# An attention and gated-recurrence block on eight cores: 20 of 39 filler products of steps 4 to 6 taken out

## What was changed

The filler stays at fewer places. In steps 4 and 5 it stays in front of row scores 0, 1, 5, 6 and 7 and score products 0 and 4, 7 places in place of 13. In step 6 it stays in front of the five score products alone, and the eight empty row-score places issue nothing. In all 19 fillers of 384 columns are left of 39. Nothing else changes, and the fillers of the last step stay.

```diff
                 def A(i):
-                    if s >= 4:
+                    if s in (4, 5) and i not in (2, 3, 4):
                         keep_clock_late(384)
                     if has(s + 2):
...
                 def scores_of(i):
-                    if s >= 4:
+                    if s == 6 or s >= 4 and i in (0, 4):
                         keep_clock_late(384)
                     if has(s):
                         scores(s, i)
```

## What the kernel has to compute

```python
h = layernorm(x) * (1 + ca) + sa                 # x: (8, 512, 128) float32
c_kv = h @ W_dkv.T
q = (h @ W_dq.T @ W_uq.T).reshape(B, T, 16, 8)
q_lat = einsum('bqhd,hdl->bhql', q, k_eff)       # k_eff from the weights alone
attn = softmax(causal(einsum('bhql,bkl->bhqk', q_lat, c_kv) / sqrt(8)))
y = einsum('bhqk,bkl->bhql', attn, c_kv) ...     # back to 128 columns with v_eff
x = x + ga * y
h = layernorm(x) * (1 + cb) + sb
for xt in h:                                     # 8 recurrent steps, one for each sequence
    f, i = sigmoid(xt @ wf.T + c @ uf.T + bf), sigmoid(xt @ wi.T + c @ ui.T + bi)
    c = f * c + i * tanh(xt @ wc.T + c @ uc.T + bc)
x = x + gb * tanh(h @ wo.T + c @ uo.T + bo)
```

## The kernel as it stood

| what | value |
|---|---|
| time, median of 3 runs | 135.21 us (135.12 to 135.77) |
| the profiled execution: time, span | 134.67 us, 132.8 us |
| spans of the 8 cores | 130.6 to 132.8 us |
| PE / DVE / ACT / POOL busy | 86% / 65% / 46% / 38% |
| PE in the chain that ended last | 56% |
| PE busy, 85.2 to 94.3 us (step 4) | 8.70 of 9.10 us, granted clock 1.00 |
| PE busy, 94.3 to 103.4 us (step 5) | 9.10 of 9.10 us, granted clock 1.00 |
| PE busy, 103.4 to 111.0 us (step 6) | 7.51 of 7.60 us, granted clock 1.00 |
| DVE busy in the same stretches | 7.42, 5.76 and 3.89 us |

### Its profile

The page is one execution under the profiler, slowest core; times in us unless marked ns, Lnnn a source line. Parts: engine busy times, 40 slices in busy tenths (PEclk is TensorE's granted clock), DMA queues, the critical chain, the costliest instruction groups (busy, mean ns, idle before and its releaser), DMA issues.

```text
span 132.8 us, 3270 instructions; the slowest of 8 cores (130.6 to 132.8 us)
## 1 busy us (share of the span) xinstructions
PE 114.8 (86%) x1210; PEld 90.6 (68%) x1210; DVE 86.8 (65%) x337; ACT 60.7 (46%) x132; POOL 50.2 (38%) x47
## 2 busy tenths in 40 slices
PE   6668888599987889899799799989999996999950
PEld 2147475396756659589479579878789795998630
DVE  6737629516899696985986995795956434075533
ACT  2200253244333775855956756544462734643230
POOL 8395265590866638494494070220000001010100
PEclk9999999958999999999999999999999999999995
DMA  3995028985976795644734354090000000000002
GB/s 78 222 318 194 2 87 222 230 252 133 251 202 140 236 221 177 149 97 158 174 65 160 114 128 162 9 230 10 0 2 5 2 10 0 0 5 0 5 0 81
DMA packets 8145, 15.04 MB, mean 113 GB/s; under 512 B 896, under 2 KB 1600, under 8 KB 8128
## 3 DMA queue, kind: packets, MB, share of 16 engines
q1 hardware_dynamic: 7552, 13.27, 36.3%
q10 hardware_dynamic: 576, 1.55, 4.6%
HBM read 10.30 MB, written 4.46 MB: 111 GB/s over the span
## 4 chain that ended last, share of the span: by engine, by line
PE 56%; DVE 22%; issue 9%; DMA 5%; ACT 4%; POOL 1%; POOLq 0%; SPq 0%; ACTq 0%; DVEq 0%
PE psM L750 20%; PE psB L750 12%; PE psY L750 8%; PE psA L750 7%; DMA W<-w 5%; DVE psA L548 4%; PE psG L750 2%; PE psG L897 2%; DVE xn L627 2%; ACT hT L351 2%; DVE stat L520 2%; DVE Qn L537 2%; PE psM L760 2%; DVE gsign L635 1%; PE psG L859 1%
## 5 line engine op out<-in xcount | busy, mean ns | idle before, releaser
L548 DVE CUSTOM_DVE_ANT_0 psA<-psA,causal_a 128x256 f32<-128x256 f32 x64 | 35.4, 568 | 17.6 <-PE psA L750 17.1
L391 ACT ACTIVATE P<-psB 128x512 f32<-128x512 f32 x40 | 23.8, 596 | 19.0 <-PE psB L750 18.9
L750 PE MATMUL psA<-Kst,Qst 96*128 96x256 f32 x64 | 26.3, 433 | 2.6 <-DVE bm L548 2.5
L750 PE MATMUL psB<-Qst,Kst 98*128 98x256 f32 (+3 forms) x128 | 24.4, 303 | 0.0
L750 PEld LDWEIGHTS psB<-Qst,Kst 98*128 98x128 f32 x128 | 18.8, 192 | 2.3 <-issue 1.7
L294 POOL TENSOR_TENSOR Qst<-Qn,W 96x1024 fp32r<-96x1024 f32 x8 | 15.1, 1890 | 9.6 <-PE psB L750 6.4
L302 POOL TENSOR_TENSOR rstd<-varp,expo 128x1 f32<-128x1 f32 (+1 forms) x5 | 2.8, 568 | 40.0 <-DVE varp L594 40.0
L750 PEld LDWEIGHTS psA<-Kst,Qst 96*128 96x128 f32 x64 | 12.3, 196 | 6.0 <-DVE bm L548 5.1
L272 POOL TENSOR_TENSOR rstd<-varp,expo 128x4 f32<-128x4 f32 x8 | 8.1, 1012 | 16.7 <-DVE varp L527 16.5
L750 PE MATMUL psM<-share 128*128 128x384 bf16 (+2 forms) x46 | 13.9, 330 | 0.0
L750 PE MATMUL psY<-share 128*128 128x256 bf16 (+1 forms) x38 | 11.8, 383 | 1.0 <-POOL share L267 1.0
(11 more groups left out here) (132 smaller groups left out, 188.2 us busy)
## 6 DMA issues: line engine op xcount, KB each, us to landing
Kst<-scratch SPq DMA_DIRECT2D x24, 256.0 KB, 4.2
scratch<-Kn SPq DMA_DIRECT2D x8, 512.0 KB, 3.8
X<-xk SPq DMA_DIRECT2D x8, 256.0 KB, 5.0
W<-w ACTq DMA_DIRECT2D x1, 768.0 KB, 10.1
W<-w ACTq DMA_DIRECT2D x1, 384.0 KB, 6.3
XO<-xo SPq DMA_DIRECT2D x1, 256.0 KB, 5.5
out<-XO SPq DMA_DIRECT2D x2, 128.0 KB, 1.8
W<-w ACTq DMA_DIRECT2D x1, 199.0 KB, 4.7
```

Source lines behind the costliest of these rows:

```text
L391: act.activation(P[b % 2][:, i], psB[:, (B_ITEMS * b + i) % 2], ACT.Exp, scale=SCALE)\
L548: dve.tensor_tensor_reduce(o, o, causal_a[:, 512 - n:512], 1.0, LOWEST, ALU.add, ALU.max, bm[:, b % 2, i:i + 1]).then_inc(S["a_reduced"], 1)
L750: return pe.matmul(o, l, r, start=start, stop=stop)
```

## Measured

New time over old: 0.9949, so faster.

Over 20 runs each, the changed kernel takes 133.96 us (133.53 to 135.23) and the kernel before 134.66 us (133.48 to 135.77). The ratio is 0.9949, 95% interval 0.9931 to 0.9968: 0.7 us less, where 1.6 us were forecast. The 135.21 us that the forecast started from was the median of three runs and 0.55 us high. In a later repeat the ratio was 0.9957 (0.9928 to 0.9987).

What follows compares the result with a forecast made beforehand. The prediction took TensorE, busy nearly all the time at full clock, to carry the chain through steps 4 to 6, with VectorE limiting parts. Gains of 0.5 + 0.6 + 0.5 = 1.6 us from 135.21 us gave 133.6 us, between 132.8 and 134.6.

Steps and rivals of the forecast that it cites:

- A filler on the chain costs 0.16 us: TensorE, steps 4 to 6: each filler costs 0.16 us of the chain, so 20 are 3.2 us at most, not all free.
- Step 4: 0.5 us from three fillers: Fillers in front of row score 2, score product 2 and row score 3 lie on the chain: 3 x 0.16 = 0.5 us.
- Four fillers behind that only turn into waits for VectorE: Fillers taken between 91.2 and 96.4 us, up to step 5's row score 2: VectorE works without a pause, so no gain.
- Step 5: 0.64 us less perhaps 0.05 us: Four fillers behind row score 2 are worth 0.64 us, less perhaps 0.05 us of waiting for the gates' inputs.
- Step 6: nothing for the two fillers ahead of the turn of the maxima: Two fillers ahead of that turn bring nothing, three behind it 0.48 us, the last three lie where the chain is VectorE's.
- All of 1.6 us is carried to the end: The summed gain of steps 4 to 6, 1.6 us, reaches the kernel's end, as the last step hangs on y's turn.
- The way to the other side: TensorE idles half a microsecond longer ahead of the last step, clock falls, products take twice as long: about 138 us; slower 0.07.

## Review

### Why the prediction was half right

The main cause of the measured 0.7 us: the change shortened the chain by 1.29 us in every core, and TensorE's granted clock, which now fell where it had held, gave about half of it back. With fillers put only into waits of the changed kernel, where they lengthen nothing, the clock held there in all eight cores of the profiled execution, and the gain was 1.37 us (ratio 0.9898, interval 0.9847 to 0.9948), the full 1.29 us of the chain within the noise. Over all cores and executions the mean span was then 1.31 us shorter than before (standard error 0.15 us), where that of the changed kernel, run again, was 0.53 us shorter (0.08 us). The same fillers in the kernel before brought 0.1 us (0.9989, 0.9956 to 1.0022), so they mend what the change caused.

The changed kernel took 133.96 us, near the 133.6 us of the forecast, and that is in part luck. The forecast gain of 1.6 us was 0.9 us too large, and the start of 135.21 us was 0.55 us too high, which hid more than half of it. The forecast gave 0.82 to a gain of over 0.5%; the ratio of 0.9949 lies just beyond that line, its interval (0.9931 to 0.9968) on both sides of it, and the 0.9957 of the changed kernel run again falls short of it.

- **A filler on the chain costs 0.16 us, and 3.2 us is the most.** Right in price: most fillers have 0.16 us of the chain before the change, some 0.18 us. The traces also bear out that most of it can't be had.
- **Step 4: 0.5 us from three fillers, up to VectorE's reduction of row score 3.** Right in size, not in place. From the gates' state product to the turn of y (the product that transposes it) it is 3.11 us, was 3.60 us, but four fillers fewer stand there. Up to the reduction of row score 3, with three fillers fewer, only 0.31 us was won (3.19 us, was 3.50 us).
- **Four fillers behind that only turn into waits for VectorE.** Right for step 5, where the two row scores still start 0.05 to 0.06 us behind the end of VectorE's reductions. But between the reductions of row scores 3 and 7 of step 4, where nothing was forecast, 0.18 us was won (3.75 us, was 3.93 us). So VectorE wasn't the only one to set the pace there. The two misses cancel, and the sum of 0.49 us came out as forecast.
- **Step 5: 0.64 us less perhaps 0.05 us.** The term was mis-sized: 0.39 us were gained. The allowance of 0.05 us for waiting in front of the gates' inputs was too small, since three of the four fillers stood between the turn of the second normalisation and those inputs and had covered ScalarE's writing of h2T. Without them TensorE waits for it: its products of the inputs start at 98.04 us, right behind ScalarE's end at 98.00 us, both in the profiled execution of the changed kernel.
- **Step 6: nothing for the two fillers ahead of the turn of the maxima, 0.5 us for the next three, nothing on the path for the last three.** Right in kind: TensorE now idles 0.36 us for VectorE at that turn, and the three brought 0.42 us; the 0.06 us that is missing is in the turn of y, which took 0.52 us of the chain in place of 0.45.
- **All of 1.6 us is carried to the end.** This is the step that failed. The path lost 1.29 us, and the rest went to the clock in two places. In 4 of 16 cores of two profiled executions of the changed kernel the granted clock was at its lower level, 1.2 GHz, for some 3.4 us from about 110 us, behind a stretch in which TensorE was busy for 2.0 of 3.5 us where it had been busy for 2.4 (its wait ahead of the first turn of the last step was 1.49 us, before 1.09 us); the 64 value products took 2.2 to 2.4 us for 1.32, and each such core lost 1.4 to 1.5 us. In both executions the slowest core of the chip was one of them. In 10 of 16 cores, 1 of 8 before, the last products took longer than 1.13 us, mostly 2.07; in 8 of them that cost 0.5 to 0.7 us. Averaged over the cores this is 4/16 x 1.45 + 8/16 x 0.6 = 0.66 us, an estimate from these rows, and 1.29 - 0.66 = 0.63 us, beside the measured 0.7 and 0.6 us. It is a mean over cores, set beside the time of the slowest; in the second of these runs the mean span over all cores and executions was shorter by 0.53 us.
- **The way to the other side: the clock falls ahead of the last step because step 6's empty places are gone, for about 138 us.** It had a chance of 0.07, and the mechanism was the true one; what was wrong was its size and its being all or nothing. It struck two of eight cores in each of the two profiled executions, lasted some 3.4 us, and was worth 1.45 us to such a core. With the fall at the end it half cancels the gain and doesn't turn it.

The three fillers behind the turn of y in step 6 looked worthless, as they lie on no path. They hold the clock near 110 us: with them back the way stayed 23.03 us, no core had the low stretch near 110 us, and the ratio was 0.9919 (0.9878 to 0.9960). With all 13 fillers of step 6 back the path was 0.41 us longer than the changed kernel's, and yet the ratio was no worse, 0.9908 (0.9877 to 0.9939).

The Trainium skill, in "TensorE: Matmul & The Clock Gate", section "What's actually happening", says that the gate follows how busy TensorE has been recently, and that its watch is free-running: "it doesn't reset when your kernel starts". The traces fit this: of eight cores running one program on the same way of 23.03 us, with TensorE busy for 2.0 us in the same 3.5 us, two fell near 110 us and six did not.

How the loss divides between the stretch near 110 us and the fall at the end can be estimated. With fillers in the two late waits alone the last products took 1.13 us in all eight cores, and the mean span was 0.82 us shorter than before, against 0.53 us for the changed kernel run again on the same chip (standard errors 0.07 and 0.08 us). So the fall at the end cost about 0.3 us, and the other 0.5 us of the 1.29 us went with the stretch near 110 us. The ratios alone don't settle it, as their intervals overlap.

What stays open is why the last products were slow in 10 of 16 cores, though the code of the last step and its idle times of 0.30 and 0.86 us are the same as before. It seems to hang on the fillers of step 6 too, in a way that isn't shown: with its last three back they were slow in 2 of 8 cores, with all 13 in none of 8.

### What to carry to other kernels

A filler product has two prices: what it costs on the chain, and what the clock does in the next lull without it. Take fillers out where TensorE has back-to-back work on the chain, and keep or add them where it waits for another engine, since there they cost nothing: in this kernel those off the path were the ones that paid. A clock fall strikes some cores and spares others (two of eight here), and a struck core can be the slowest, which sets the time. So read the clock and the length of one fixed group of products in all cores, not in one. It doesn't count in full: each fall near 110 us cost its core 1.45 us, but all falls together cost the kernel 0.6 to 0.7 us. The cores also reach step 4 over 2 us apart, so a struck core is not always the last.

### What was not expected of the hardware

- The clock fell behind a lull in which TensorE was still busy 2.0 of 3.5 us, at a granted clock of 1.00 throughout. With step 6's fillers in place, and TensorE busy for 2.4 of the 3.5 us, it fell there in none of 16 cores (the kernel before, and steps 4 and 5 changed alone).
- The same last products, behind the same waits, took 1.13 us in 7 of 8 cores before, and 1.58 to 2.08 us in 10 of 16 cores of the changed kernel: a change in steps 4 to 6 slowed products 16 us behind them.
- Between the cores the pieces of the path agree to 0.02 us, while the time at which a core reaches step 4 differs by 2.4 us (85.3 to 87.7 us before).
